# Expert rows gathered by a token list in a two-layer mixture-of-experts kernel

## The diff under test

Nothing is scattered into slots. SyncE writes all token rows once, in order of tokens, to `token_rows`. For each slot the kernel computes its token: TensorE sums, over all 32 pairs of token block and choice, a product of two one-hots, one of the place in the tile (`at_place`), one of the tile, weighted by the token number in two parts (`token_parts`: block base minus T from ScalarE, place in block from VectorE). An empty slot gets a token of T + p; for the gather such indices are out of bounds and fetch nothing, but for the first 16 partitions, which fetch the last row. GpSimd gathers the rows of a tile by an indirect DMA, eight tiles ahead, into `rows`, which moves to another place and is set to zero at first. The additions have four output buffers; the wait for the addition two tiles back (same DRAM sum) moves from VectorE to GpSimd, and the small GpSimd instruction `pause` goes. The loops of TensorE and VectorE have blocks of eight tiles, and GpSimd's loop is unrolled. The tile's expert, in layer 0, is a product on TensorE (`after_end`) in place of a comparison and a reduction of 2048 elements on one partition. The empty rows are not written any more.

```diff
-SLOT_TILES = ((0, 2), (2, NT))
 RING = 4
+LIST_AFTER = (3, 7)
+ROW_RING = 8
+OUT_RING = 4
...
-        slot_rows = [nc.dram_tensor(f"slot_rows{L}", (TILES[L] * P, W), F32).ap() for L in range(2)]
+        token_rows = [nc.dram_tensor(f"token_rows{L}", (T, W), F32).ap() for L in range(2)]
...
# sync
+                def rows_out():
+                    by_token = token_rows[L].rearrange("(t p) n -> p t n", p=P)
...
+                    sp.dma_start(by_token[:, :, 0:D], xn[:, :, 0:D]).then_inc(S("rows_out"), 16)
+                    sp.wait_ge(S(f"slot_no{L}"), 1)
+                    sp.dma_start(by_token[:, :, D:W], xn[:, :, D:W]).then_inc(S("rows_out"), 16)
                 sp.wait_ge(S(f"attn_proj{L}"), NT)
                 if L == 0:
+                    rows_out()
                     sp.wait_ge(S("tile_expert"), 1)
                 for r in range(RING):
                     weights_in(r, expert_of(r))
+                if L == 1:
+                    rows_out()
# gpsimd
-                        pool.indirect_dma_start(
-                            out=slot_rows[L], out_offset=bass.IndirectOffsetOnAxis(ap=slot_i[:, n:n + 1], axis=0),
-                            in_=xn[:, i, :], in_offset=None, bounds_check=TILES[L] * P - 1, oob_is_err=False)\
-                            .then_inc(S(f"scattered{L}"), 16)
...
+                def rows_in(i):
+                    r = i % ROW_RING
+                    if i >= ROW_RING:
+                        pool.wait_ge(S("e_tr"), E0[L] + i - ROW_RING + 1)
+                        pool.wait_ge(S("e_pick"), E0[L] + i - ROW_RING + 1)
+                    pool.indirect_dma_start(
+                        out=rows[:, r, :], out_offset=None, in_=token_rows[L],
+                        in_offset=bass.IndirectOffsetOnAxis(ap=row_of_slot[L][:, i:i + 1], axis=0),
+                        bounds_check=T - 1, oob_is_err=False).then_inc(S(f"rows_{r}"), 16)
+                def add_rows(i):
                     pool.wait_ge(S("e_sb"), E0[L] + i + 1)
-                    pool.tensor_tensor(pause[:, r:r + 1], empty[:, 0:1], empty[:, 1:2], ALU.add).then_inc(S("e_seen"), 1)
-                    pool.wait_ge(S(f"acc_start{L}"), 16 * 3)
+                    if i >= 2:
+                        pool.wait_ge(S(f"added_{i % 2}"), 16 * (E0[L] // 2 + i // 2))
                     pool.indirect_dma_start(
-                        out=acc[L][r % 2], out_offset=bass.IndirectOffsetOnAxis(ap=token[:, r:r + 1], axis=0),
-                        in_=erows[:, r % 2, :], in_offset=None,
-                        compute_op=ALU.add).then_inc(S(f"added_{r % 2}"), 16)
+                        out=acc[L][i % 2], out_offset=bass.IndirectOffsetOnAxis(ap=token[L][:, i:i + 1], axis=0),
+                        in_=erows[:, i % OUT_RING, :], in_offset=None,
+                        compute_op=ALU.add).then_inc(S(f"added_{i % 2}"), 16)
+                pool.wait_ge(S("tokens"), L + 1)
+                pool.wait_ge(S("rows_out"), 32 * (L + 1))
+                for i in range(ROW_RING):
+                    rows_in(i)
+                pool.wait_ge(S(f"acc_start{L}"), 16 * 3)
+                for i in range(TILES[L]):
+                    if i + ROW_RING < TILES[L]:
+                        rows_in(i + ROW_RING)
+                    add_rows(i)
# tensor
+                def list_tokens():
+                    wide = 2 * TILES[L]
+                    parts = token_parts(L)
+                    for q in range(QUARTERS):
+                        pe.wait_ge(S("token_hi"), NT * L + QT * (q + 1))
+                        pe.wait_ge(S("listed"), 2 * QUARTERS * L + 2 * (q + 1))
+                        for i in range(QT * q, QT * (q + 1)):
+                            for k in range(K):
+                                mm = pe.matmul(ps[:, 5, 2 * P:2 * P + wide], at_place[:, i, k, :],
+                                               parts[:, i, k, :, :].rearrange("p a n -> p (a n)"),
+                                               start=(i == 0 and k == 0), stop=(i == NT - 1 and k == K - 1))
+                    mm.then_inc(S("token_ps"), 1)
                 for u in range(2, nsc * NC):
                     shared_up(u)
+                    if u == LIST_AFTER[L]:
+                        list_tokens()
# scalar
+                    if u == 2:
+                        for i in range(NT):
+                            nc.scalar.activation(parts[:, i, :, 0, :], (in_tile if L == 0 else onehot)[:, i, :, :],
+                                                 ACT.Copy, scale=float(i * P - T)).then_inc(S("token_hi"), 1)
...
-                def rows_in(blk, r):
-                    act.dma_start(rows[:, r, :], slot_rows[L][bass.ds((blk * RING + r) * P, P), :])\
-                       .then_inc(S(f"rows_{r}"), 16)
# vector
+                def tokens():
+                    n = TILES[L]
+                    less, fill = token_less[:, 0:n], filler[:, 0:n]
+                    dve.wait_ge(S("token_ps"), L + 1)
+                    ch.link(v.tensor_copy(fill, ps[:, 5, 2 * P + n:2 * P + 2 * n]))
+                    ch.link(v.tensor_tensor(less, ps[:, 5, 2 * P:2 * P + n], fill, ALU.add))
+                    ch.link(v.tensor_scalar(fill, less, 0.0, own_first[:, 0:1], ALU.is_equal, ALU.mult))
+                    ch.link(v.scalar_tensor_tensor(token[L][:, :], less, float(T), fill, ALU.add, ALU.add))
+                    v.tensor_scalar(row_of_slot[L][:, :], token[L][:, :], row_limit[:, 0:1], None, ALU.min)\
+                     .then_inc(S("tokens"), 1)
...
                 def e_out(blk, r, first):
-                    if not (first and r < 2 and L == 0):
-                        dve.wait_ge(S(f"added_{r % 2}"), 16 * (E0[L] // 2 + 2 * blk + r // 2))
-                    v.tensor_scalar(erows[:, r % 2, :], ps[:, 4 + r % 2, 0:D], egate[:, r:r + 1], None, ALU.mult)\
+                    if not (first and r < OUT_RING):
+                        dve.wait_ge(S(f"added_{r % 2}"), 16 * (E0[L] // 2 + ROW_RING // 2 * blk + (r - OUT_RING) // 2 + 1))
+                    v.tensor_scalar(erows[:, r % OUT_RING, :], ps[:, 4 + r % 2, 0:D], egate[:, r % RING:r % RING + 1], None,
+                                    ALU.mult).then_inc(S("e_sb"), 1)
```

More of the change, by code:

```diff
@@ L57 @@
 E0 = (0, TILES[0])
-R0 = (0, TILES[0] // 4)
 NR = (E, E + 1)
-SLOT_TILES = ((0, 2), (2, NT))
 RING = 4
+ROW_RING = 8
+OUT_RING = 4
+QUARTERS = 4
+QT = NT // QUARTERS
+R0 = (0, TILES[0] // ROW_RING)
+W0 = (0, TILES[0] // RING)
 SLOTS_AT = D
 GATES_AT = D + K
-TOKEN_AT = D + 2 * K
-W = TOKEN_AT + 1
+W = D + 2 * K
 def exp_steps():
@@ L311, in build @@
         KAf = KA[:, :, :].rearrange("p h t -> p (h t)").bitcast(F32)
-        rows = X[:, 0:RING * W].rearrange("p (r n) -> p r n", r=RING)
+        erows = X[:, 0:OUT_RING * D].rearrange("p (r n) -> p r n", r=OUT_RING)
         rowsT = X[:, 1088:1600].rearrange("p (r k n) -> p r k n", r=2, k=KD)
@@ L324, in build, with token_parts @@
         w_rest = KAf[:, RING * EW:RING * (EW + D)].rearrange("p (r n) -> p r n", r=RING)
[L325 to L328, removed]
+        rows = KAf[:, RING * (EW + D):RING * (EW + D) + ROW_RING * W].rearrange("p (r n) -> p r n", r=ROW_RING)
+        Vf = V[:, :, :, :].rearrange("p a b c -> p (a b c)")
+        at_place = Vf[:, 0:2048].bitcast(BF16).rearrange("p (t k n) -> p t k n", t=NT, k=K)
+        def token_parts(L):
+            return Vf[:, 2048:2048 + NT * K * TILES[L]].bitcast(BF16)\
+                .rearrange("p (t k a n) -> p t k a n", t=NT, k=K, a=2)
+        in_tile = X[:, 9216:10240].bitcast(BF16).rearrange("p (t k n) -> p t k n", t=NT, k=K)
+        empty = sb("empty", [P, D])
+        own_first = sb("own_first", [P, ROW_RING])
+        own = sb("own", [P, ROW_RING])
         mine = sb("mine", [P, RING, K])
         egate = sb("egate", [P, RING])
-        token = sb("token", [P, RING], I32)
+        token = [sb(f"token{L}", [P, TILES[L]], I32) for L in range(2)]
+        row_of_slot = [sb(f"row_of_slot{L}", [P, TILES[L]], I32) for L in range(2)]
+        row_limit = sb("row_limit", [P, 1])
+        token_less = X[:, 2624:2624 + TILES[0]]
+        filler = X[:, 2688:2688 + TILES[0]]
         iota_e = sb("iota_e", [P, E])
-        iota_t = sb("iota_t", [1, TILES[0]])
+        iota_t = sb("iota_t", [P, TILES[0]])
+        iota_p = sb("iota_p", [P, P], BF16)
+        after_end = sb("after_end", [E, TILES[0]], BF16)
         upto = sb("upto", [E, 2, E], BF16)
@@ L503, in _ @@
             ch = Chain(pool, S("pool_own"))
[L504 to L509, removed]
+            ch.step(pool.memset(empty[:, :], 0.0))
+            ch.step(pool.iota(own_first[:, :], pattern=[[P, ROW_RING]], base=0, channel_multiplier=1,
+                              allow_small_or_imprecise_dtypes=True))
+            ch.step(pool.iota(row_limit[:, :], pattern=[[0, 1]], base=T, channel_multiplier=1,
                               allow_small_or_imprecise_dtypes=True))
@@ L590, in add_rows @@
-                def add_rows(blk, r):
```

(99 more changed lines are left out.)

105 lines of the change are left out of this document (42 added, 63 removed).

## What the kernel has to compute

```python
# layer 0, intermediate width 192; every choice is computed
top_vals, top_idx = top_k(x @ router_w.T + router_b, 4)
combine = one_hot(top_idx, 32) weighted by softmax(top_vals) * 1.8
g, u = silu(einsum('th,eih->tei', x, gate_w)), einsum('th,eih->tei', x, up_w)
out = einsum('tei,ehi,te->th', g * u, down_w, combine) + shared(x)

# layer 1, intermediate width 176; an expert takes at most 128 tokens
w_topk, sel = top_k(softmax(x @ w_router), 4)
buf[e, pos] = x[tok]                     # pos: rank of the choice in its expert, dropped from 128 on
y = (silu(buf @ w_gate[e]) * (buf @ w_up[e])) @ w_down[e]
out[tok] += y[e, pos] * w_topk           # dropped choices add nothing
out = x_in + out + sigmoid(x @ w_shared_gate) * shared(x)
```

## Where the time went without the edit

| | |
|---|---|
| median of 3 runs | 943.18 us |
| the profiled execution's own time | 947.38 us |
| its span in the trace | 944.4 us |
| TensorE busy | 739.8 us (78%) |
| VectorE busy | 484.3 us (51%) |
| ScalarE busy | 330.6 us (35%) |
| GpSimd busy | 307.8 us (33%) |
| scatters into slot_rows (L585), both layers | 64, 64.8 us busy |
| additions (L597), both layers | 96, 149.8 us busy |
| share of GpSimd in the chain that ended last | 18% |
| TensorE busy from 780 to 800 us (layer 1, shared expert) | 20.00 us |
| weights of a tile (two transfers), its rows, its addition | 512 and 64 KB, 132.5 KB, 128 KB |
| end of the last shared product of layer 1 | 810.8 us |

### Profiler output for the unedited kernel

One profiled execution on the slowest core, in us unless ns is written; L12 is line 12 of the kernel. 1 busy time (PEld: TensorE's weight loads), 2 busy tenths in 40 slices (PEclk: granted clock), 3 DMA queues, 4 the chain that ended last, 5 costly groups with the idle time before them and its releaser, 6 DMA issues.

```text
span 944.4 us, 14673 instructions
## 1 busy us (share of the span) xinstructions
PE 739.8 (78%) x4353; PEld 430.6 (46%) x4353; DVE 484.3 (51%) x1442; ACT 330.6 (35%) x660; POOL 307.8 (33%) x369
## 2 busy tenths in 40 slices
PE   4979999867628989998981467899995799998870
PEld 2523443235316666665760242334323446766650
DVE  3299776045503344443343699877805732344434
ACT  3524666722102222222220435357682310222211
POOL 1410111200672455554452044011120067255550
PEclk9999999985767999999896687999998699999985
DMA  2460752800545999999986036002002011699964
GB/s 86 130 182 22 233 169 76 265 1 0 169 154 159 271 259 262 265 270 246 232 241 151 0 118 195 5 10 95 2 1 99 0 68 37 176 265 244 255 141 139
DMA packets 90106, 134.41 MB, mean 142 GB/s; under 512 B 11355, under 2 KB 68554, under 8 KB 89936
## 3 DMA queue, kind: packets, MB, share of 16 engines
q1 hardware_dynamic: 59280, 101.44, 33.6%
q0 software_dynamic: 16896, 19.37, 11.9%
q10 hardware_dynamic: 13888, 13.06, 5.4%
HBM read 80.74 MB, written 40.06 MB: 128 GB/s over the span
## 4 chain that ended last, share of the span: by engine, by line
PE 35%; DVE 20%; POOL 18%; issue 17%; DMA 5%; ACT 3%; POOLq 0%; ACTq 0%; DVEq 0%
POOL acc L597 14%; DVE mx L1163 9%; PE ps L722 6%; PE ps L706 5%; PE ps L783 5%; PE ps L677 4%; DMA acc<-X,token 3%; POOL slot_rows L585 3%; PE ps L817 3%; PE ps L643 2%; PE ps L624 2%; POOL pause L595 2%; ACT X L951 2%; PE ps L751 2%; PE ps L765 1%
## 5 line engine op out<-in xcount | busy, mean ns | idle before, releaser
L1163 DVE TENSOR_REDUCE mx<-ps 128x1 f32<-128x512 f32 (+3 forms) x304 | 179.6, 654 | 45.2 <-PE ps L680 37.1
L951 ACT ACTIVATE X<-ps 128x1024 f32<-128x1024 f32 (+1 forms) x192 | 146.0, 810 | 84.9 <-PE ps L706 84.4
L597 POOL DMA_INDIRECT acc<-X,token x96 | 149.8, 1560 | 15.0 <-issue 14.7
L840 PE MATMUL ps<-X,KA 128*128 128x128 f32 x1152 | 150.9, 282 | 2.0 <-DMA KA<-in_ex 1.6
L840 PEld LDWEIGHTS ps<-X,KA 128*128 128x128 f32 x1152 | 140.7, 197 | 5.7 <-issue 3.5
L677 PE MATMUL ps<-KA,QA 112*128 112x512 bf16 (+3 forms) x384 | 114.8, 347 | 15.5 <-DVE mx L1163 6.9
L1366 DVE TENSOR_SCALAR X<-ps,egate 128x256 f32<-128x256 f32 x96 | 46.4, 484 | 147.9 <-DMA acc<-X,token 144.1
L574 POOL TENSOR_SCALAR_AFFINE_SELECT X<-X 128x512 f32<-128x512 f32 x64 | 40.7, 636 | 233.0 <-ACT X L951 233.0
L1019 ACT ACTIVATE X<-ps 128x256 f32<-128x256 f32 x96 | 36.8, 384 | 220.8 <-PE ps L828 90.8
L585 POOL DMA_INDIRECT slot_rows<-xn,slot_i x64 | 64.8, 1012 | 123.5 <-issue 73.7
L706 PE MATMUL ps<-QA,KA 114*128 114x512 bf16 (+3 forms) x384 | 92.7, 327 | 3.6 <-ACT X L951 3.4
(11 more groups left out here) (185 smaller groups left out, 860.9 us busy)
## 6 DMA issues: line engine op xcount, KB each, us to landing
KA<-in_ex SPq DMA_DIRECT2D x96, 512.0 KB
slot_rows<-empty SPq DMA_DIRECT2D x12, 1060.0 KB, 10.3
X<-slot_rows ACTq DMA_DIRECT2D x96, 132.5 KB
KA<-in_dn SPq DMA_DIRECT2D x64, 64.0 KB
X<-acc SPq DMA_DIRECT2D x8, 512.0 KB, 4.9
QA<-X SPq DMA_DIRECT2D x28, 128.0 KB, 2.6
KA<-X SPq DMA_DIRECT2D x28, 128.0 KB, 2.6
QA<-w_sdn SPq DMA_DIRECT2D x28, 128.0 KB, 2.6
```

The source lines that it names most:

```text
L597: pool.indirect_dma_start(out=acc[L][r % 2], out_offset=bass.IndirectOffsetOnAxis(ap=token[:, r:r + 1], axis=0), in_=erows[:, r % 2, :], i ...
L840: mm = pe.matmul(ps[:, 2 + r % 2, m * P:(m + 1) * P], w_ex[:, r, col:col + P], rowsT[:, r % 2, k, :], start=(k == 0), stop=(k == KD - 1))
L951: nc.scalar.activation(probs[:, st % PB, 2 * p:2 * p + 2, off:CH], ps[:, 4 + 2 * p:6 + 2 * p, off:CH], ACT.Exp, scale=SCALE).then_inc(S(f" ...
L1163: v.tensor_reduce(mx[:, part, i, h0:h0 + nh], ps[:, n % RB, 0:nh * w].rearrange("p (h w) -> p h w", h=nh), AX.X, ALU.max)\
```

## A guess before measuring

The prediction took the first layer's routing through GpSimd's scatters and the expert loops' output-buffer round trip as bounds, with GpSimd the next limit. 943 - 16 (routing) + 3 (second-layer list) - 14 (loops) = 916 us, range 895 to 937 us.

## Measured

New time over old: 0.9823, so faster.

The kernel with the change takes 928.57 us, the median of 10 runs, where the kernel before took 942.9 us in 10 runs beside them. The ratio of the means (928.1 and 944.9 us) is 0.9823, with a 95% interval of 0.9783 to 0.9863: 17 us faster, 13 to 20 us by the interval; the two medians lie 14 us apart. The two executions that were profiled lie 20 us apart, so the table explains a few us more than the change is worth on average.

The account below looks back on a forecast made before the run.

Parts of the forecast that it names:

- The routing: First layer, slots to first expert work: without the 32 scatters, rows ready near 258 to 262 us; about 16 us removed.
- pushed from 265 to 271 us: First layer: TensorE's shared-expert work ends the wait, delayed from 265 to about 271 us by the token list's products.
- Four buffers break this cycle: Expert loops: four output buffers end the 6.5 us round trip for two tiles, 3.25 us each, behind VectorE's waits.
- GpSimd's issue, 3.15 us a tile: Expert loops: a gather and an addition per tile make GpSimd the next limit, at about 3.15 us.
- The sum: Whole kernel: 943 us less 16, plus 3, less 14 gives 916 us.
- + 3: Second layer: TensorE is busy throughout and the scatters are hidden, so the token list costs about 3 us.
- the sign: Whole kernel: faster by over 1%, chance 0.84; within 1%, 0.09; slower by over 1%, 0.07.
- a loop gain of 14 us: Expert loops: the first layer's 64 tiles gain 11 us, the second's 32 tiles 3 us.
- The other side: Expert loops: gathers costing 1.56 us make tiles 3.7 us; 96 tiles lose 36 us, ending near 965; slower had chance 0.07.

## Afterwards

### Why the prediction came out as it did

**The main cause.** The kernel is 17 us faster because 32 scatters of GpSimd, 1.34 us each, no longer stand between the routing of layer 0 and its first expert tile. That tile starts at 263.65 us and not at 287.29 us. With those scatters put back into the changed kernel, for nothing, it took 958.1 us beside 943.2 us of the kernel before, and 928.6 us without them; with 31 of the 32 taken out of the kernel before and nothing else changed (its tiles then work on empty rows), it took 0.9796 of its time, the whole change 0.9823.

**The routing: right in kind, too small.** The prediction gave 16 us for this stretch; in the two traces it was 23.6 us. It had TensorE's shared-expert work ending the wait, which it does, but pushed from 265 to 271 us by the token list. In the trace it ends at 263.0 us. Two things lie behind this. The list pushes less than 6 us: its 32 products cost TensorE 2.3 us (1.06, 0.61 and 0.61 us, with 1.1 us of waits between), and where VectorE makes the one-hot of the tiles for it (2.29 us), it is rid of the comparison and reduction for the tile experts (2.18 and 2.29 us). Against the kernel before with 31 of its scatters left out, whose shared expert ended at 260.5 us, the push is 2.5 us. And about 4 us of the 23.6 us are not the change's: in the profiled execution of the kernel before, TensorE's granted clock was 0.50 from 220 to 230 us, where it was 0.67 in the changed kernel and in the one with 31 scatters left out. The slots stood at 239.4 us in the first and at 235.6 us in the last, after the same instructions. That leaves about 20 us for the change.

**The step that failed: "Four buffers break this cycle."** The prediction read a round trip out of the profile, 6.5 us for two tiles: VectorE writes an output buffer, GpSimd adds it to a DRAM sum, the landing frees the buffer. It took the two output buffers for what closes that cycle, and put GpSimd's issue, 3.15 us a tile, in its place. But the cycle has a second cause: there are two DRAM sums, and an addition may not start before the one two tiles back has landed in the same sum. The change moved that wait from VectorE to GpSimd. It did not remove it. The pace of layer 0 went from 3.34 to 3.50 us a tile, where 3.15 us was forecast. In the changed kernel, from the 17th to the 56th tile, an addition followed the one two tiles back by 7.08 us in the mean (6.66 us before) and by 6.49 us at the least, which is just two of GpSimd's own 3.25 us. Going back to two buffers left the time where it was (0.9858 to 0.9823, with overlapping intervals); four sums gave 30 us, in a kernel that leaves out reading two of them back. The slower pace did not lengthen the tiles of layer 0, 212.8 us in both kernels: with four buffers TensorE ran further ahead, so that its last product came 10.5 us after the 57th addition and not 17.9 us, and the additions were left for the drain.

**Why slower than either limit.** GpSimd's own pair of gather and addition takes 3.25 us. With GpSimd rid of gathers the pace was 3.22 us, by the round trip alone; with four sums it was 3.22 us, by GpSimd alone (3.25 us, but for the last distance, which has no gather in it); with both it was 2.82 us, TensorE's own; with neither, 3.50 us. Two limits so close on one in-order engine add up in part: an addition that lands late makes GpSimd stand still (4.46 us for a pair in place of 3.25), and one that lands early gives nothing back, since GpSimd has no slack. The prediction took the larger of the two.

**The sum.** It was 943 - 16 + 3 - 14 = 916 us. The terms came out, in the two traces, as -23.6 for the routing (some 4 of it that one execution's clock); +4.2 for all between the last addition of layer 0 and the first tile of layer 1, of which 1.2 us lie in the shared expert's stretch that now holds the list (746.62 to 811.59 us before, 728.74 to 794.88 us after: 65.0 and 66.1 us) and 2.1 us in the wait for the sums to be read back; and -1.3 for the two tile loops with their drains (0 and -5.8 for the tiles, +2.8 and +1.7 for the drains) in place of -14. With 1.8 us more at the end that is -18.9 us. The time lay inside the stated range of 895 to 937 us, and the sign was right, but that was in part luck: a routing gain set 4 us too low (8 us by the two traces) made up for some of a loop gain of 14 us, of which 1.3 us was there.

**The other side.** The strongest way to slower was a gather that costs GpSimd as much as an addition, 1.56 us. It costs 1.05 us, near a scatter's 0.98 us, so this way stayed shut.

**The wait itself.** The Trainium skill, on its page "DMA: Bandwidth & Descriptors", section "Rules for kernel authors", says that an accumulating DMA reads its destination and writes it later, that another write in between is lost, and that the earlier DMA's semaphore is to be waited for. No run here shows such a loss; the rule is why this wait can't just be dropped, and why the way out is more sums. The same page of the Trainium skill, section "Anatomy of one DMA", fits 2.0 us plus the bytes at 436 GB/s for one DMA, which by that figure would be an estimated 2.3 us for an addition's 128 KB. The trace of the changed kernel comes near it only for what follows GpSimd's own part, and only with no weights on their way: the last addition of layer 0 went out at 484.02 us, GpSimd was done with it 1.55 us later, and it landed 2.24 us after that, 3.79 us in all. Among the weights the wait is longer: from issue to landing the median was 6.1 us in the middle of the tiles, 4.5 us of it after GpSimd's part.

### What to carry to other kernels

When a ring of buffers looks like the limit, list everything that has to be free again before the next turn: here the destination of an accumulation was a second ring of two beside the output buffers, and of the two rings only the wider one of sums made the pace faster (3.50 to 3.22 us a tile). Count what the wider ring costs at its end too, here more sums to read and add. When a second job is given to an in-order engine, add up its busy and issue times per turn and compare them with the round trips it must wait for; if two come within a few per cent, the pace can be worse than either (here 3.50 us beside 3.22 and 3.25 us). Work between two stages that serves only the layout of data, as 32 scatters of 1.34 us did, is worth more than its share of busy time says, because the engine that matters is idle all the while.

### What the runs showed of the hardware

- A DMA share near 1 did not say what the engines could still carry. At 3.34 us a tile the 16 DMA engines showed shares of 0.95 to 1.01 and 264 GB/s from 340 to 440 us; at 2.82 us a tile, in the kernel with four sums and plain loads in place of the gathers, they showed 1.05 and 280 GB/s. Nor does the share go by the bytes: from 476 to 482 us of the changed kernel, with the weights all in, it was 0.54 at 61 GB/s.
- An addition of 128 KB into DRAM landed 3.7 to 3.8 us after its issue once the weights were in (473.21, 477.64 and 484.02 us of the changed kernel), and 5.4 us (before) to 6.1 us (after) in the median during the tiles (from GpSimd's start to VectorE's resuming, in those of tiles 17 to 56 where VectorE waited for it: 35 and 33). That a gather in the same queue makes it longer is not shown by this: without any gather it was also 5.9 us, both with the plain loads and in the kernel before with only one of its 32 scatters.
- Reading the two sums back took 4.0 us before and 6.1 us after in the chain of waits, also with four sums (6.3 us). The traces show why: the reads of the first sum went out 4.6 us ahead of those of the second before (504.10 and 508.69 us), and 1.9 us ahead after (485.94 and 487.83 us). Counted from the first read to the end of that piece of the chain it is 8.6 and 8.0 us: the reading was no slower, but less of it was done when the last addition landed.
- TensorE's lower clock level lasted differently in two executions of the same instructions: after a stretch with about 1 us of work in 10 us, the granted clock from 220 to 230 us was 0.50 in the kernel before and 0.67 in the same kernel with only one of its 32 scatters, which come later; and the slots came 3.8 us apart (239.4 and 235.6 us).
